# A four-layer graph kernel: dst rows of x fetched in edge order, a third sort, dense pass moved behind the third layer

**Trace summary.** How to read it: one execution, slowest core, us unless ns; L and a number is a source line. 1 busy time by engine, 2 the same in 40 slices (tenths; PEclk the granted TensorE clock), 3 DMA queues, 4 the chain that set the end, 5 groups by cost and what they waited for, 6 DMA issues and landing times.

```text
span 2599.8 us, 13229 instructions
## 1 busy us (share of the span) xinstructions
PE 973.6 (37%) x3762; PEld 586.7 (23%) x3762; DVE 1136.8 (44%) x2057; ACT 514.8 (20%) x889; POOL 1551.8 (60%) x1489
## 2 busy tenths in 40 slices
PE   0126664543151774236375425565610000270000
PEld 0014432322131443123123113333400000140000
DVE  8778887877987335003547103622140000630000
ACT  1016764321020222111001203232300101020000
POOL 0077777777777754730003740477787777877777
PEclk9999997555565887768677857798865555595555
DMA  4214433121111211010001013202521111000000
GB/s 138 101 40 117 118 103 79 45 47 29 21 25 26 70 40 49 12 40 14 19 0 54 13 27 106 55 13 57 151 71 22 25 25 25 12 12 11 11 11 11
DMA packets 140286, 120.04 MB, mean 46 GB/s; under 512 B 30522, under 2 KB 122615, under 8 KB 139831
## 3 DMA queue, kind: packets, MB, share of 16 engines
q1 hardware_dynamic: 79054, 65.53, 8.4%
q0 software_dynamic: 47040, 27.92, 6.2%
q10 hardware_dynamic: 14112, 25.70, 3.0%
HBM read 68.25 MB, written 52.06 MB: 46 GB/s over the span
## 4 chain that ended last, share of the span: by engine, by line
POOL 42%; DVE 19%; issue 16%; PE 14%; DMA 4%; ACT 2%; POOLq 1%; SPq 0%; DVEq 0%; ACTq 0%
POOL out L530 16%; POOL big L520 15%; PE ps L808 9%; POOL edge_rows L525 6%; POOL upd L530 5%; DVE rest L1221 4%; DVE rest L1222 4%; PE ps L908 1%; DMA table<-rows 1%; DMA edge_rows<-attS 1%; PE ps L836 1%; DVE rest L1216 1%; DVE rest L1246 1%; DVE big L1515 1%; PE ps L820 1%
## 5 line engine op out<-in xcount | busy, mean ns | idle before, releaser
L525 POOL DMA_INDIRECT edge_rows<-table,from x147 | 161.6, 1100 | 482.0 <-SPq L465 388.6
L520 POOL DMA_INDIRECT big<-attN,from x196 | 233.6, 1192 | 192.2 <-DVEq L1316 131.1
L530 POOL DMA_INDIRECT out<-rest,src_end x196 | 227.1, 1159 | 64.9 <-issue 59.4
L520 POOL DMA_INDIRECT big<-in_x,src_id x196 | 198.0, 1010 | 62.7 <-issue 62.7
L520 POOL DMA_INDIRECT big<-in_x,dst_id x196 | 195.7, 998 | 66.0 <-issue 63.1
L530 POOL DMA_INDIRECT out<-big,dst_end x196 | 192.5, 982 | 66.1 <-issue 64.7
L520 POOL DMA_INDIRECT big<-row,src_row x196 | 194.4, 992 | 62.8 <-issue 62.8
L1484 DVE SCALAR_TENSOR_TENSOR big<-ps,cols,hid 128x896 f32<-128x896 f32 x42 | 48.3, 1151 | 410.8 <-ACT hid L637 410.8
L1515 DVE TENSOR_TENSOR_SCAN big<-not_start,big 128x896 f32<-128x896 uint8 (+1 forms) x29 | 58.3, 2012 | 276.4 <-ACT big L618 275.7
L530 POOL DMA_INDIRECT upd<-edge_rows,home x147 | 145.5, 990 | 44.8 <-issue 44.8
L820 PE MATMUL ps<-ident,hid 128*128 128x128 f32 (+1 forms) x147 | 29.9, 367 | 335.1 <-ACT res L618 306.6
(11 more groups left out here) (304 smaller groups left out, 2471.8 us busy)
## 6 DMA issues: line engine op xcount, KB each, us to landing
edge_rows<-attS SPq DMA_DIRECT2D x21, 700.0 KB
big<-in_x ACTq DMA_DIRECT2D x49, 256.0 KB, 2.9
out<-big ACTq DMA_DIRECT2D x49, 256.0 KB, 2.1
table<-rows SPq DMA_DIRECT2D x21, 448.0 KB, 3.0
rows<-upd SPq DMA_DIRECT2D x21, 448.0 KB, 4.0
row<-big SPq DMA_DIRECT2D x7, 896.0 KB, 5.1
attS<-big SPq DMA_DIRECT2D x7, 700.0 KB, 3.7
attN<-big SPq DMA_DIRECT2D x1, 4882.8 KB
```

The costliest lines, as they stand in the source:

```text
L520: nc.gpsimd.indirect_dma_start(out=o, out_offset=None, in_=t, in_offset=bass.IndirectOffsetOnAxis(ap=index[:, m:m + 1], axis=0)).then_inc( ...
L525: nc.gpsimd.indirect_dma_start(out=o, out_offset=None, in_=t, in_offset=bass.IndirectOffsetOnAxis(ap=index[:, m:m + 1], axis=0), bounds_ch ...
L530: nc.gpsimd.indirect_dma_start(out=t, out_offset=bass.IndirectOffsetOnAxis(ap=index[:, m:m + 1], axis=0), in_=i, in_offset=None, bounds_ch ...
```

**Starting point.**

- median of 3 runs: 2597.51 us (2589.56 to 2601.56)
- profiled execution: 2601.54 us, span 2599.8 us
- busy PE / DVE / ACT / POOL: 973.6 / 1136.8 / 514.8 / 1551.8 us
- chain that ended last: POOL 42%, DVE 19%, issue 16%, PE 14%, DMA 4%
- POOL indirect DMAs: 1470 issued (6 x 196, 2 x 147)

**Task.**

```python
x = layernorm(x + L0(x, ea16))   # messages relu([x[dst], ea16] @ W1 + b1) @ W2 + b2, summed by src
x = layernorm(x + L1(x))         # attention over the edges of one src, 4 heads, values x[dst]
x = layernorm(x + L2(x, ew))     # x[dst] * ew, summed by src, @ weight
out = relu(mlp((1 + eps) * x + segment_sum(relu(x[src] + ea32), dst)))   # L3
return layernorm(x + out)
```

**Change tried.**

- x by `dst` is fetched in the edges' own order (200 gathers on 125 partitions) straight into the attribute row, which grows from 50 to 81 floats and loses its `dst` column. It needs no sort. Then x by `src`, then the attribute rows (196 gathers each).
- A third sort turns the src order round, so that the sort by `dst` no longer waits for a gather.
- The x by dst columns are turned on TensorE inside each block of the first layer, and no longer ahead of it.
- The dense pass leaves the front. It now runs on the three engines among the seven blocks of the last layer's gather: 150 steps, then 57 per block (490 in all), with one PSUM tile a lane.
- The third layer's update is scattered into the third part of a 96-float row (`row5`); the layer norm of the dst side is done after that row has been gathered, so the pair rows are stored before the update. The gather of these rows comes ahead of all puts, and the first put waits for the dense stores.
- Rows in DRAM are laid out by partition, contiguous per block; the mask scans are cut in 14 pieces each; the index registers of the updates are loaded ahead of the wait for the table.

```diff
-FILL = (0, 50, 5)
+FILL = (150, 57, 57, 57, 57, 57, 57)
...
         def rows128(t, b):
-            return t.rearrange("(b k p c) w -> b p k (c w)", b=NB, k=KB, p=P, c=C)[b]
+            n = KB * C * t.shape[1]
+            return t.rearrange("(p m) w -> p (m w)", p=P)[:, b * n:(b + 1) * n]
...
-            pool.wait_ge(attn_out, 16)
+            pool.wait_ge(ids_in, 16)
+            for r in range(ER):
+                gather(nat_att[:, r * ATT + XD:r * ATT + XD + F], x, nat_dst, r, ax[r // ER8])
+
             pool.wait_ge(idx_rdy, 1)
+            pool.wait_ge(nat_rows, 2)
+            for b in range(NB):
+                for i, m in tiles(b):
+                    gather(S[:, b * W + i * F:b * W + (i + 1) * F], x, sG, m, gx)
+
+            pool.wait_ge(attn_out, 16 * EG)
             for b in range(NB):
                 if b >= 2:
                     pool.wait_ge(atts_out[b % 2], 16 * uses(b))
-                    pool.wait_ge(dcol, b - 1)
+                    pool.wait_ge(d_rows, b - 1)
                 for i, m in tiles(b):
                     gather(att_buf[b % 2][:, i * ATT:(i + 1) * ATT], attN, eI, m, ga[b % 2])
 
-            pool.wait_ge(dcol, NB + 1)
-            for b in range(NB):
-                for i, m in tiles(b):
-                    gather(D[:, b * W + i * F:b * W + (i + 1) * F], x, dG, m, gx[1])
-            for b in range(NB):
-                for i, m in tiles(b):
-                    gather(T2[:, b * W + i * F:b * W + (i + 1) * F], x, sG, m, gx[0])
...
-                pool.wait_ge(table_out, L + 1)
                 nb = C * NT // BG
+                to, at_ = (thirds, home3) if L == 2 else (upd, home)
                 if L == 0:
                     pool.wait_ge(idx_rdy, 3)
 
                     for i in range(nb):
                         first.append(pool.value_load(home[0:1, i * BG:i * BG + 1], min_val=0, max_val=65535))
+                pool.wait_ge(table_out, L + 1)
...
-            for l in range(DL):
-                pool.wait_ge(dst_[l], 16 * dense_blocks(l))
-            put(0, final_s, sU, range(EARLY))
             for b in range(2):
                 pool.wait_ge(r4_out[b], 16 * uses(NB + 1 - b))
             for b in range(NB):
                 if b >= 2:
-                    pool.wait_ge(act_n[b % 2], before["from4", b - 2].act + 2)
+                    pool.wait_ge(act_n[1], before["from4", b - 2].act + 1)
+                    pool.wait_ge(dve_n[1], before["from4", b - 2].dve + 1)
                 for i, m in tiles(b):
-                    gather(g4_buf[b % 2][:, i * ROW4:(i + 1) * ROW4], row4, jI, m, g4[b % 2])
-            put(0, final_s, sU, range(EARLY, NB))
+                    gather(g4_buf[b % 2][:, i * ROW5:(i + 1) * ROW5], row5, jI, m, g4[b % 2])
+            for l in range(DL):
+                pool.wait_ge(dst_[l], 16 * dense_blocks(l))
+            put(0, final_s, sU, range(NB))
             pool.wait_ge(fin, 16 * C * NT)
             put(1, D, dUI, range(NB))
...
+            pack(low, tmp, va[:, 0:SC])
+            r = net_sort(1, 15)
...
-                if owed[0]:
-                    dense_some(1)
-                    owed[0] -= 1
...
                     else:
-                        dve.wait_ge(act_n[l], before["from4", b].act + 3)
+                        dense_some(FILL[b])
+                        n = before["from4", b]
+                        dve.wait_ge(pe_n[1], n.pe)
+                        dve.wait_ge(g4[b % 2], 16 * C * KB * (uses(b) + 1))
+                        rows = g4_buf[b % 2].rearrange("p (m w) -> p m w", w=ROW5)
+                        v.tensor_tensor(X3[1].rearrange("p (m f) -> p m f", f=F), rows[:, :, F:2 * F], rows[:, :, 2 * F:3 * F],
+                                        ALU.add).then_inc(dve_n[1], 1)
+                        dve.wait_ge(act_n[1], n.act + 2)
                     scan_block(fb, fb, NS, b, False, SW if L == 1 else W)
...
                 if L == 2:
                     for b in range(NB):
+                        to4(b)
+                    for b in range(NB):
                         final(0, final_s, b)
-                for b in range(NB):
-                    ln_out(b % 2, before["other", L, b], blk(D, b), shift)
-                    if L == 2:
-                        to4(b)
-                if L == 2:
                     read_masks(1)
```

More of the change, by code:

```diff
@@ L44 @@
 EP, ER = 125, 200
-ATT = 16 + 32 + 1 + 1
+EG = 8
+ER8 = ER // EG
+XD, A16, A32, AW = 0, F, F + 16, 2 * F + 16
+ATT = AW + 1
 ROW4 = 2 * F
+ROW5 = 3 * F
+FULL = EDGES // 256
+LEFT = EDGES - 256 * FULL
 NEG = -1.0e30
@@ L60 @@
 NW = 9 * C + 5
-N_CONST = 12
+N_CONST = 9
 assert SUB * HEADS == F and SW * SUB == J and NT % KB == 0 and ROWS % (P * BG) == 0
@@ L124, in count_steps @@
             for b in range(NB):
+                step(b % 2, "to_row4", "to4", b)
+            for b in range(NB):
                 step(b % 2, "mlp", "last", 0, b)
                 step(b % 2, "final", "final", 0, b)
-        for b in range(NB):
-            step(b % 2, "ln_rows", "other", L, b)
-            if L == 2:
-                step(b % 2, "to_row4", "to4", b)
+        else:
+            for b in range(NB):
+                step(b % 2, "ln_rows", "other", L, b)
+    before["dense"] = [Count(*now[l]) for l in range(2)]
     for b in range(NB):
-        step(b % 2, "from_row4", "from4", b)
+        step(1, "from_row4", "from4", b)
     before["sums", 3] = before["back", 3] = Count(*now[1])
     for b in range(NB):
+        step(b % 2, "ln", "other", 2, b)
         step(b % 2, "mlp", "last", 1, b)
@@ L179, in build @@
         iop = part(SC)
[L181 to L184, removed]
+        work = sb("work", [P, 8 * W])
+        nat32, nat_w, nat_dst = big[0:EP, 0:6400], big[0:EP, 6400:6600], big[0:EP, 6600:6800].bitcast(I32)
+        flat_src, flat_dst = (work[:, a:a + SC].bitcast(I32) for a in (3200, 3456))
+        index2, gray = (work[:, a:a + 2 * SC].bitcast(I32) for a in (3712, 4224))
+        nat_att = big[0:EP, 4 * J - ER * ATT:4 * J]
+        nat16 = work[0:EP, 0:3200]
+        assert 4 * J - ER * ATT >= 6800 and 4224 + 2 * SC <= 7 * W
         NS, NE, PF, QB = (sb(n, [P, J], U8) for n in ("not_start", "not_end", "first_seg", "last_seg"))
[L186 to L189, removed]
+        RI, AB, HB, X3 = ([work[:, (2 * t + i) * W:(2 * t + i + 1) * W] for i in range(2)] for t in range(4))
         RA = sb("edge_rows", [P, KB * C * ATT])
         mask8 = RA[:, 0:98].bitcast(U8).rearrange("p (m f) -> p m f", m=2)
-        G = [RA[:, i * BG * F:(i + 1) * BG * F] for i in range(4)]
+        G = [X3[1][:, i * BG * F:(i + 1) * BG * F] for i in range(4)]
+        zeros = X3[1]
         ident = sb("ident", [P, P])
@@ L232, in build @@
         rowb = X3[0][0:1, 0:2 * P + 1]
-        sG, dG, jI = (sb(n, [P, C * NT], I32) for n in ("src_id", "dst_id", "src_row"))
+        sG, jI, home3 = (sb(n, [P, C * NT], I32) for n in ("src_id", "src_row", "home_third"))
         sU = sb("src_end", [P, C * NT], I32)
@@ L244, in build @@
         dR, dA, dH, dX = ([S[:, (4 * l + i) * DW:(4 * l + i + 1) * DW] for l in range(DL)] for i in range(4))
-        dP = [[(ps[0][0], ps[0][1], ps[1][0])[l][:, u * DW:(u + 1) * DW] for u in range(2)] for l in range(DL)]
+        dP = [ps[0][l // 2][:, l % 2 * DW:(l % 2 + 1) * DW] for l in range(DL)]
         inv = sb("inverse", [P, max(DL * 4 * DR, 2 * KB * C)])
@@ L267, in build @@
         pool_ok = sem("pool_chain")
+        ax = [sem(f"x_dst_rows{i}") for i in range(EG)]
+        d_rows = sem("dst_rows")
         ga = [sem("att_rows0"), sem("att_rows1")]
-        dcol = sem("dst_col")
         atts_out = [sem("atts_out0"), sem("atts_out1")]
-        gx = [sem("x_src_rows"), sem("x_dst_rows")]
+        gx = sem("x_src_rows")
         pe_n = [sem("pe_lane0"), sem("pe_lane1")]
@@ L305, in build @@
         NA = KB * C * ATT
-        att_buf = [T1[:, i * NA:(i + 1) * NA] for i in range(2)]
-        N4 = KB * C * ROW4
+        att_buf = [T2[:, i * NA:(i + 1) * NA] for i in range(2)]
+        ra_rows = RA[:, :].rearrange("p (m w) -> p m w", w=ATT)
+        N4, N5 = KB * C * ROW4, KB * C * ROW5
         r4_buf = [T1[:, i * N4:(i + 1) * N4] for i in range(2)]
-        g4_buf = [T2[:, i * N4:(i + 1) * N4] for i in range(2)]
+        g4_buf = [T2[:, i * N5:(i + 1) * N5] for i in range(2)]
         before, _ = count_steps()
         order = dense_order()
-        def kview(t):
-            return t.rearrange("p (k w) -> p k w", k=KB)
         def dense_blocks(l):
@@ L408, in _ @@
             masks_in(0)
-            for b in range(NB):
-                sp.wait_ge(ga[b % 2], 16 * C * KB * (uses(b) + 1))
-                sp.dma_start(rows128(attS, b), kview(att_buf[b % 2])).then_inc(atts_out[b % 2], 16)
+            sp.wait_ge(nat_rows, 3)
+            for i in range(EG):
+                sp.wait_ge(ax[i], 16 * ER8)
+                sp.dma_start(attN.rearrange("(p r) w -> p (r w)", r=ER)[:, i * ER8 * ATT:(i + 1) * ER8 * ATT],
```

(169 more changed lines are left out.)

182 lines of the change are left out of this document (85 added, 97 removed).

**Estimate beforehand.** VectorE's sorts with dense steps bound the front, GpSimd alone the end. Third-layer pick near 1565 us, dense pass near 1775, first put about 2170, two 259 us passes: near 2690; predicted 2685 us, range 2600 to 2750.

**After the run.** Change in run time: +9.2%.

The changed kernel takes 2833.76 us against 2595.94 us before (medians of four runs each): ratio 1.0917, 95% interval 1.0889 to 1.0946, so 238 us or 9.2% slower. The direction was forecast, the size was not (2685 us, at most 2750).

A forecast was written before the change was run, and what follows sets the result against it.

The forecast's parts named there:

- The main cause, which the prediction named: Tail: the dense pass delays GpSimd's first put to about 2170 us, though the row gather alone would allow 1950.
- the gain in front: Before layer three: first layer gains about 60 us, perhaps 30 more by the third table; pick near 1565, not 1655 us.
- The sum: Whole kernel: first put at about 2170 us, then two passes of 259 us, ending near 2690 us.
- 1.3 us a gather: GpSimd ahead of the first layer: 596 gathers from about 6 us, 1.3 us each, end near 785 us.
- the terms behind the third update: Tail: norms end 59 us after the pick, final blocks 78, pairs and scans 75, dense pass near 400 us.
- The pair blocks: VectorE behind the third layer: row pairs and mask scans, between or behind norms and final blocks, take an estimated 75 us.
- The dense stretch: Tail: the dense pass starts near 1775 us and, with waits for ScalarE and seven interleaved blocks, takes near 400 us.
- the bound of 300 us on VectorE: Dense pass: nine VectorE operations a block of some 0.69 us, over 49 blocks, take at least 300 us.
- two passes of puts: Kernel's end, on GpSimd: two passes of 259 us each after the first put, ending near 2690 us.
- The way to a faster kernel that the prediction named: Tail: dense pass mostly hides behind the 255 us gather, GpSimd stalls under 100 us, end near 2560; faster 0.13.

**Why the prediction was right in direction and wrong in size.**

**The main cause, which the prediction named.** The forecast said that the dense pass over the untouched nodes, moved behind the third layer, would hold back GpSimd's first put. That is so, and it is most of the 238 us. With the dense pass left out, the changed kernel falls from 2834 to 2593 us and the old one from 2596 to 2531 us: it costs 241 us in its new place and 65 us in the old one, 176 us more. The trace of the changed kernel shows the loss on GpSimd, whose puts end the kernel: in the gather of the last layer's rows it waits 193 us for row buffers, which the other engines free block by block among their dense steps, and then 70 us for the last dense stores. Without the dense pass 34 us of the one wait are left and nothing of the other. With the dense pass alone put back in front all waits of the tail fall from 279 to 51 us, though the kernel only falls to 2745 us, because there the pass runs in one piece behind the sorts and delays the first layer by 148 us. The other 62 us of the 238 are the rest of the redesign; without the dense pass the changed kernel's first update starts 41 us after the old one's (969.5 against 928.7 us), so most of them arise in front.

**The step that failed most: the gain in front.** The sum ended at 2690 us; of the 144 us beyond it 65 had arisen by the start of the third update, 39 more by the first dense step, 31 in the dense stretch and 8 in the puts. The prediction let GpSimd's gathers ahead of the first layer end at 785 us, the first layer gain 60 us and the third update start 90 us earlier than before. The gathers ended at 833 us, the first layer gained 8 us (843 against 850), and the update started 25 us earlier. The failed term is "1.3 us a gather" (its count of 596 is four too high: 200 + 196 + 196 are 592). That price was read from 128-row instructions, but the 200 gathers of x by dst fetch 125 rows each and took 1297 ns and 309 ns of issue between them, 1.61 us, where 128-row gathers of x beside them took 992 and 319 ns. With these gathers filled up to 128 rows they fell to 974 ns, the third update started at 1563 us, where the forecast had it (1565), and the kernel fell from 2834 to 2778 us. That is still above the forecast's 2750, so the terms behind the third update failed as well.

The Trainium skill (DMA: Bandwidth & Descriptors, section "Why a DMA increments its semaphore by 16 and not by 1") says that the descriptor code takes the largest number of DMA engines, up to 16, that divides the slowest dimension of both sides. By that 128 rows would use 16 engines and 125 rows 5 (an estimate worked out from the page). The page does not say what that does to the issue on GpSimd, and no run here shows how many engines either used: that 125 rows issue more slowly is shown, why is not.

**What the forecast saw but did not price.** All three gathers stood ahead of the first layer, though one of them (x by src) is needed only after it. The forecast counted that gather in its sum and did not ask what the order cost. With x by src behind the attribute rows the first layer started at 618 us instead of 843 us, the first update's pick came at 860 us instead of 974 us, and the kernel took 2721 us, 113 us less. That order and the 125-row gathers are worth 113 and 55 us in separate runs. Each alone is near or above the 62 us by which the redesign is slower when both kernels leave out the dense pass; whether the two add up was not tried.

**The pair blocks.** An estimated 75 us for the pair blocks and the mask scans, which stand between the third update's start and the first dense step, measured 86 + 31 us: 86 from the first pair block to the first final block (1692.7 to 1778.3 us), 31 for the scans (1847.5 to 1878.6 us). The loads of edge rows, for which each pair block waits, took 10 us and not the 5 us that the same loads take in the third layer's messages; beside them run stores that write 256 bytes of each row of 384. With those stores made contiguous the loads took 7.4 us and the kernel 2818 us, so the short runs are 16 us of the miss.

**The dense stretch.** Forecast near 400 us, measured 425 us from the first step at 1879 us to the first put at 2304 us; the bound of 300 us on VectorE was right (316 us busy, the last layer's blocks among it). The same pass alone in front took 370 us, at a granted TensorE clock of 1.00 (the upper of its two levels) where the tail had 0.88 (a mean over both); how much of the difference is the clock's and how much the interleaved blocks' was not tried. The start was forecast at 1775 us and came at 1879 us, for the reasons above. Behind the first put all went nearly as said: two passes of puts took 528 us against 518 us in the sum.

The way to a faster kernel that the prediction named was that the dense pass hides behind the gather of the last layer's rows. For that it would have to start when the gather does. The gather started at 1777 us and the dense pass at 1879 us; as 150 dense steps stand ahead of the first gathered block's use, the third block's gather had to wait 149 us for its buffer.

**What to carry to other kernels.**

Work that fills other engines' idle time is best judged by what it costs where it stands: leave it out in the old place and in the new one, and compare. When one engine's long queue bounds a stage, put first what the next stage waits for, and what it needs later behind it. Before summing a count times a row's mean time, look whether the new instructions have the same shape as the row's.

**What was not expected of the hardware.**

- An indirect gather of 125 rows cost GpSimd 1297 ns, one of 128 rows into the same tile 974 ns, with the same sorts beside both: three rows fewer cost 0.32 us more.
- Before the change two gathers took 12.9 us each, and each ended within 0.8 us of the end of a whole mask scan on VectorE (GpSimd's two gathers, then VectorE's two scans):

```profile
145.03 12.86 POOL L520 DMA_INDIRECT big<-attN,from  x1 [0.30 <-issue]
158.19 12.81 POOL L520 DMA_INDIRECT big<-attN,from  x1 [0.30 <-issue]
...
143.90 13.22 DVE L1348 TENSOR_TENSOR_SCAN first_seg<-not_start 128x6272 uint8<-128x6272 uint8 x1
157.05 13.20 DVE L1349 TENSOR_TENSOR_SCAN last_seg<-not_end 128x6272 uint8<-128x6272 uint8 x1
```

  With the scans cut in pieces of some 1.1 us a gather beside them took 1.9 us instead of 1.2. The Trainium skill (SBUF — State Buffer, section "Who interferes with whom") has one port pair shared by VectorE and GpSimd, which in VectorE's two-port modes whoever issues first holds for the whole instruction; scans are not among the operations it names. The trace agrees in that the gathers are held until a scan ends; no run here shows that the ports are the cause.
